# Dealing edges to partitions in blocks of 52, and counting node degrees in the scatter instead of in the maximum pass

**Trace summary.** How to read it: one execution, slowest core, us unless ns; L and a number is a source line. 1 busy time by engine, 2 the same in 40 slices (tenths; PEclk the granted TensorE clock), 3 DMA queues, 4 the chain that set the end, 5 groups by cost and what they waited for, 6 DMA issues and landing times. The chain is left out here.

```text
span 3724.9 us, 88026 instructions
## 1 busy us (share of the span) xinstructions
PE 2668.6 (72%) x19674; PEld 1960.5 (53%) x19675; DVE 2561.5 (69%) x7923; ACT 1605.8 (43%) x4084; POOL 2006.7 (54%) x2354
## 2 busy tenths in 40 slices
PE   2324455555555378888888888888889777779399
PEld 1213333343343278888888888888862222244245
DVE  7735666666666388888888888888867499920601
ACT  2012222222222267777777777777756233210201
POOL 0007777777777788888888888888840000000100
PEclk9966776776776689999999999999989899969697
DMA  9992222222222167777777777777757488747082
GB/s 384 415 373 72 81 80 76 81 80 77 80 80 77 58 177 210 208 210 209 211 208 211 210 210 209 209 210 208 213 188 252 158 296 296 266 181 260 38 333 86
DMA packets 702423, 696.70 MB, mean 187 GB/s; under 512 B 51182, under 2 KB 633536, under 8 KB 692640
## 3 DMA queue, kind: packets, MB, share of 16 engines
q1 hardware_dynamic: 672386, 636.28, 54.5%
q0 software_dynamic: 25792, 54.52, 4.3%
q10 hardware_dynamic: 4190, 5.22, 0.4%
HBM read 340.91 MB, written 354.90 MB: 187 GB/s over the span
## 5 line engine op out<-in xcount | busy, mean ns | idle before, releaser
L893 POOL DMA_INDIRECT sorted_rows<-rows,posi x806 | 778.0, 965 | 338.7 <-issue 313.1
L1173 DVE SCALAR_TENSOR_TENSOR acc<-acc,keep,pm 128x256 f32<-128x256 f32 x1504 | 716.9, 477 | 160.3 <-DMA count_matrices<-acc 117.5
L1004 POOL TENSOR_SCALAR ohs_e<-iota,rt 128x128 f32<-128x128 f32 x1128 | 671.5, 610 | 11.4 <-DMA rt<-sorted_rows 11.4
L841 PE MATMUL s_peq<-sb_w1bb,eT 128*128 128x256 f32 x806 | 353.5, 533 | 436.3 <-ACT eT L708 417.4
L1100 PE MATMUL pm<-ohw_e,ohs_e 128*128 128x128 f32 x3008 | 662.0, 302 | 0.0
L1013 POOL TENSOR_TENSOR hid<-pre_e,excess 128x512 f32<-128x512 f32 x376 | 520.5, 1384 | 236.2 <-ACT excess L1040 236.2
L1106 PE MATMUL px<-PN,dT 128*128 x4512 | 498.0, 219 | 0.2 <-ACT dT L1047 0.2
L1056 ACT ACTIVATE ohw_e<-ohd_e,rt 128x128 f32<-128x128 bf16 x1504 | 474.6, 386 | 0.0
L1100 PEld LDWEIGHTS pm<-ohw_e,ohs_e 128*128 128x128 f32 x3008 | 458.8, 193 | 0.0
L1099 PE MATMUL pm<-ohd_e,ohs_e 128*128 128x128 bf16 x1504 | 333.8, 222 | 153.8 <-DVE acc L1173 140.2
L841 PEld LDWEIGHTS s_peq<-sb_w1bb,eT 128*128 128x128 f32 x806 | 173.6, 266 | 475.9 <-ACT eT L708 468.0
(11 more groups left out here) (299 smaller groups left out, 4434.4 us busy)
## 6 DMA issues: line engine op xcount, KB each, us to landing
count_matrices<-acc SPq DMA_DIRECT2D x1504, 128.0 KB, 2.1
ab<-count_matrices SPq DMA_DIRECT2D x75, 1600.0 KB, 8.0
sorted_rows<-zrow SPq DMA_DIRECT2D x188, 528.0 KB
rt<-sorted_rows SPq DMA_DIRECT2D x376, 264.0 KB, 3.1
arb<-count_matrices SPq DMA_DIRECT2D x25, 1664.0 KB, 6.8
arb<-count_matrices SPq DMA_DIRECT2D x25, 1536.0 KB, 6.4
ef<-in_edge_attr_dram SPq DMA_DIRECT2D x58, 364.0 KB
sorted_rows<-rows,posi POOLq DMA_INDIRECT x806
```

The costliest lines, as they stand in the source:

```text
L841: nc.tensor.matmul(pe_q[:, q % 2, 0:2 * D], eT[:, q % 2, :], w1bb[:], start=True, stop=True).then_inc(s_q, 1)
L893: pool.indirect_dma_start(sortd, bass.IndirectOffsetOnAxis(ap=posi[:, h, c:c + 1], axis=0), rows[:, h, c, :], None).then_inc(s_sc[h], 16)
L1004: last = nc.gpsimd.tensor_scalar(ohs[:, k % BUFS, j, :], iota128[:], rt[:, k, j, D + 1:D + 2], None, ALU.is_equal)
L1173: nc.vector.scalar_tensor_tensor(acc[:, k % SUMS, j, :], before, keep[:, at:at + 1] if isinstance(at, int) else keep[:, ds(at, 1)], pm[:, ...
```

**Starting point.**

| what | value |
|---|---|
| time, median of 3 | 3722.58 us |
| the profiled execution, its own time | 3726.63 us |
| its span in the profile | 3724.9 us |
| clearing of the rows | until 279.9 us (first indirect store), 410 to 415 GB/s |
| scatter stage, 806 indirect stores | 279.9 to 1302.3 us; DMA share 0.25, 77 GB/s |
| edge stage | about 1304 to 2801 us |
| pass for the maximum | 2801.6 to 2937.4 us; PE busy 135.78 us, DVE 93.27 us, ACT 79.48 us |
| DMA in that pass | share 0.66, 239 GB/s |
| granted clock of TensorE | 0.70 in the scatter, 0.99 in the pass for the maximum |

**Task.**

```python
src, dst = edge_index
# layer 0: message per edge, summed by source
h = leaky_relu(concat([h[dst], edge_feats], 1) @ msg_w1 + msg_b1)
aggregated = segment_sum(h @ msg_w2 + msg_b2, src)
# layer 1: attention
e = leaky_relu(s_src[src] + s_dst[dst])
m = segment_max(e, dst)
ex = exp(e - m[dst]); alpha = ex / segment_sum(ex, dst)[dst]
out = segment_sum((rel_table[etype, 0] * alpha)[:, None] * z[src], dst)
# layers 2 and 3: graph convolution and neighbour mean
deg = segment_sum(ones, dst)
```

**Patch.** Edges are dealt to the partitions in blocks of 52: 15 blocks of 128 x 52 edges, and a last one of 26 columns, so that the feature load of a body is one DMA over 128 partitions, with one semaphore per buffer. The index loads follow the same dealing. A third one-hot, of the destination within its tile, is made for each half body; thirteen matmuls against the one-hot of the destination tile count the degrees of 13 columns, into a free piece of the lookups' PSUM bank, and VectorE adds them to the degrees. The two work tiles of the ranks and relation weights become bf16. The column sums of the pass for the maximum, their copies, and the matmuls that turned them go.

```diff
 # first stage, SyncE
-                        av = a[0:(P - 1) * EC].rearrange("(p c) -> p c", c=EC)
-                        sp.dma_start(raw[0:PW, k, :], av[0:PW, :]).then_inc(s_ix, 16)
-                        sp.dma_start(raw[PW:P - 1, k, :], av[PW:P - 1, :]).then_inc(s_ix, 16)
-                        sp.dma_start(raw[P - 1:P, k, 0:ER], a[(P - 1) * EC:E].rearrange("(p c) -> p c", p=1)).then_inc(s_ix, 16)
+                        at = NBLK * P * BC
+                        sp.dma_start(raw[:, k, 0:NBLK * BC].rearrange("p (m c) -> p m c", c=BC),
+                                     a[0:at].rearrange("(m p c) -> p m c", p=P, c=BC)).then_inc(s_ix, 16)
+                        sp.dma_start(raw[0:TP, k, NBLK * BC:EC], a[at:at + TP * TC].rearrange("(p c) -> p c", c=TC)).then_inc(s_ix, 16)
+                        sp.dma_start(raw[TP:TP + 1, k, NBLK * BC:NBLK * BC + TR],
+                                     a[at + TP * TC:E].rearrange("(p c) -> p c", p=1)).then_inc(s_ix, 16)
...
 # scatter
+                ohL = sb2("ohL", [P, 2, CH, P], F16)
-                junkW = sb2("junkW", [P, CH, NREL])
-                junkR = sb2("junkR", [P, CH, P])
+                junkW = sb2("junkW", [P, CH, NREL], BF16)
+                junkR = sb2("junkR", [P, CH, P], BF16)
...
+                def load(eng, m, b):
+                    eav = ea[0:NBLK * P * BC, :].rearrange("(m p c) d -> m p c d", p=P, c=BC)
+                    eng.dma_start(ef[:, b, :, :], eav[ds(m, 1), :, b * K:(b + 1) * K, :].squeeze(0)).then_inc(s_row[b], 16)
...
+                    with sp.Fori(1, NBLK) as m:
                         for b in range(2):
-                            for h in range(2):
-                                sp.wait_ge(s_te, (m * 2 + b - 2) * PAIRS + (MEET + 1, PAIRS)[h])
-                                load(sp, m * 2 + b, b, h)
-                                load_last(sp, m * 2 + b, b, h, CH)
+                            sp.wait_ge(s_te, (m * 2 + b - 1) * PAIRS)
+                            load(sp, m, b)
...
+                        nc.vector.tensor_tensor(ohL[:, h, :, :], iota128[:].unsqueeze(1).to_broadcast([P, CH, P]),
+                                                lo[:, 0, c].unsqueeze(2).to_broadcast([P, CH, P]), ALU.is_equal)
...
                         dve.wait_ge(s_lk, n + 1)
+                        nc.vector.tensor_tensor(DEG[:], DEG[:], lk[:, CH * NT:(CH + 1) * NT], ALU.add)
...
 # scatter, TensorE, first part of the lookups
+                            for c in range(CH):
+                                nc.tensor.matmul(lk[:, CH * NT:(CH + 1) * NT], ohL[:, h, c, :], ohD[:, h, c, :],
+                                                 start=(c == 0), stop=(c == CH - 1), skip_group_check=True)
...
 # pass for the maximum
-                            sp.wait_ge(s_dg, ((i - 1) * R + r) * 2 + 2)
-                    dve.wait_ge(s_dg, 2 * NT)
-                    for c, (a, b) in enumerate(CUTS):
-                        nc.vector.tensor_copy(DG[0:1, a:b], pg[:, c, 0:b - a])
-                            for c, (a, b) in enumerate(CUTS):
-                                last = nc.tensor.matmul(pg[:, c, 0:b - a], ones[:, 0:1],
-                                                        ab[:, r, :, :].rearrange("p q d -> p (q d)")[:, a:b],
-                                                        start=first and r == 0, stop=final and r == R - 1,
-                                                        skip_group_check=True)
...
 # stage after it
-                    for t in range(NT):
-                        last = nc.tensor.matmul(pd[:, t:t + 1], DG[0:1, t * P:(t + 1) * P], ones[0:1, 0:1], start=True, stop=True)
-                    last.then_inc(s_d, 1)
-                    dve.wait_ge(s_d, 1)
-                    nc.vector.tensor_copy(DEG[:], pd[:, 0:NT])
```

More of the change, by code:

```diff
@@ L31 @@
 EC = -(-E // P)
-ER = E - (P - 1) * EC
 NREL = 100
@@ L38 @@
 assert EC % (2 * CH) == 0
+BC = 4 * CH
+NBLK = EC // BC
+TC = EC - NBLK * BC
+assert TC == 2 * CH
+TP, TR = divmod(E - NBLK * P * BC, TC)
 G = 4
@@ L214, in build @@
                 NS = -(-EC // SUB)
-                PW = P - 16
                 CLEARED = TT // ZR * 7 // 10
@@ L380, in _ @@
                     nc.vector.memset(w1bb[:], 0.0).then_inc(s_pd, 1)
-                    nc.vector.memset(raw[:, 2, ER:EC], 0).then_inc(s_pd, 1)
-                    nc.vector.memset(raw[:, 0:2, ER:EC], NP - 1).then_inc(s_pd, 1)
+                    nc.vector.memset(raw[:, 2, NBLK * BC:EC], 0).then_inc(s_pd, 1)
+                    nc.vector.memset(raw[:, 0:2, NBLK * BC:EC], NP - 1).then_inc(s_pd, 1)
                     nc.vector.memset(eps[:], EPS)
@@ L579, in build @@
                 BODIES = NCH // 2
-                PW = P - 16
                 PARTS = ((0,), (1,), (2, 3))
-                ef = sb2("ef", [P, 2, 2, CH, ED])
+                ef = sb2("ef", [P, 2, K, ED])
                 eT = sb2("eT", [2 * ED, 2, P])
@@ L604, in build @@
                 lk = pb2("s_looked", [P, BANK])
-                s_row = [[sem("s_row%d_%d" % (b, h)) for h in range(2)] for b in range(2)]
+                s_row = [sem("s_row%d" % b) for b in range(2)]
                 s_tl = sem("s_tables_in")
@@ L627, in build @@
                 block = ctx.enter_context(nc.Block())
-                efv = [ef[:, b, :, :, :].rearrange("p h c d -> p (h c d)") for b in range(2)]
+                efv = [ef[:, b, :, :].rearrange("p c d -> p (c d)") for b in range(2)]
                 rowv = rows[:].rearrange("p h c w -> p (h c) w")
@@ L651, in _ @@
                         sp.dma_start(zv[ds(n, 1)].squeeze(0), zrow[:].rearrange("p k w -> p (k w)")).then_inc(s_zd, 16)
-                    whole = ER // CH // 2
-                    even = whole // 2 * 2
-                    with sp.Fori(1, even // 2) as m:
+                    with sp.Fori(1, NBLK) as m:
                         for b in range(2):
-                            for h in range(2):
-                                sp.wait_ge(s_te, (m * 2 + b - 2) * PAIRS + (MEET + 1, PAIRS)[h])
-                                load(sp, m * 2 + b, b, h)
-                                load_last(sp, m * 2 + b, b, h, CH)
[L660 to L668, removed]
+                            sp.wait_ge(s_te, (m * 2 + b - 1) * PAIRS)
+                            load(sp, m, b)
+                    sp.wait_ge(s_te, (BODIES - 2) * PAIRS)
+                    at = NBLK * P * BC
+                    sp.dma_start(ef[0:TP, 0, :, :], ea[at:at + TP * TC, :].rearrange("(p c) d -> p c d", c=TC)).then_inc(s_row[0], 16)
+                    sp.dma_start(ef[TP:TP + 1, 0, 0:TR, :], ea[at + TP * TC:E, :].unsqueeze(0)).then_inc(s_row[0], 16)
                 @block.scalar
@@ L673, in _ @@
                     for b in range(2):
-                        for h in range(2):
-                            load(act, b, b, h)
-                            load_last(act, b, b, h, CH)
+                        load(act, 0, b)
                     act.dma_start(keep[:], tilef[0:TT].partition_broadcast(P)).then_inc(s_tl, 16)
@@ L780, in _ @@
                     link(nc.vector.memset(base[:], 0.0))
+                    link(nc.vector.memset(DEG[:], 0.0))
                     begin(0, 0, True)
@@ L844, in step @@
                         for q in range(PAIRS):
[L845 to L848, removed]
+                            if q == 0:
+                                pe.wait_ge(s_row[b], m * 16 + (32 if final else 16))
+                            if q in (0, MEET) and not (first and q == 0):
+                                project(*prev(i, q), first)
                             nc.tensor.matmul(pe_t[:, q % 2, 0:P], efv[b][:, 2 * q * ED:2 * (q + 1) * ED], ident[:], is_transpose=True,
@@ L1499, in build @@
                 un = ctx.enter_context(nc.sbuf_tensor("un", [P, NT, P], F32))
-                pg = ctx.enter_context(nc.psum_tensor("m_pg", [1, len(CUTS), BANK], F32))
                 MXv = MX[:].rearrange("p (q d) -> p q d", q=NT)
@@ L1505, in build @@
                 s_mx = sem("m_max")
-                s_dg = sem("m_degree")
                 s_ago = sem("m_act_passed")
@@ L1577, in build @@
                 tp = ctx.enter_context(nc.psum_tensor("x_tp", [P, 2, BANK], F32))
-                pd = ctx.enter_context(nc.psum_tensor("x_pd", [P, BANK], F32))
                 pr = ctx.enter_context(nc.psum_tensor("x_pr", [2 * NT, BANK], F32))
@@ L1581, in build @@
                 s_r = sem("x_reduced")
-                s_d = sem("x_degrees")
                 s_m = sem("x_rows")
```

**Effect.** New time over old: 1.0055, so slower.

The changed kernel takes 3745.10 us (median of 8 runs, 3741.35 to 3750.19) against 3725.46 us for the kernel before (median of 8 runs as well): a ratio of 1.0055, with a 95% interval of 1.0044 to 1.0066. It is slower by about 20 us, where 42 us less were forecast (3722.6 to 3681). The span of the profiled execution went from 3724.9 to 3742.0 us.

A forecast was written before the change was run, and what follows sets the result against it. GpSimd's indirect stores were taken to set the scatter's pace, TensorE to be last in the pass for the maximum. The sum was 3722.6 - 54 (pass) + 12 (start), about 3681 us, range 3663 to 3704.

The forecast's parts named there:

- The scatter was counted as nothing: Scatter stage: indirect stores set the pace, the added 2.1 us fits VectorE's 2.6 us wait per conversion, so nothing is added.
- The length of the new one-hot: Scatter stage: 1,664 elements a partition, estimated from 591 ns for 416 at 1.9 us a half body.
- The other side that was named: Scatter: one-hot and matmuls wholly in VectorE's loop, 4 us against 2.6 of slack, add 87 us, ending at 3768; slower 0.09.
- The pass for the maximum: Pass for the maximum: without TensorE's end, copies and tiny matmuls it ends near 2898 instead of 2952.3, giving 54 us back.
- The start: Before the first scatter: index loads become about 6,070 small packets instead of 1,155 of 3 KB, about 12 us more.
- the price of a small packet: Index loads at the start: a packet of 208 bytes or less costs 60 ns, a large one 149 ns; 23 us against 11.
- The dealing was counted as free apart from the start: Scatter stage: nothing counted for the feature loads, which have a body's time; only the index loads at the start cost.

**Why the prediction was wrong.**

The main cause: the new one-hot, a VectorE instruction of 1.89 us with two inputs in SBUF, blocks GpSimd's indirect stores, which set the pace of the scatter. The stage went from 1022.4 to 1085.8 us. In it 58 stores began inside a one-hot and were held until it ended, 59.5 us in all. With one of the two inputs read from PSUM instead, and everything else of the change kept, the stage took 1029.2 us and the kernel 3690.31 us instead of 3745.10. So the block costs about 56 us, all that the pass for the maximum gave back (53.6 us), and a little more.

- The scatter was counted as nothing, and this is the step that failed. The reasoning was that GpSimd's stores limit the stage (964 ns and 0.30 us of issue each), that VectorE has 2.6 us of slack a half body, and that 2.1 us more therefore fit. They did fit: VectorE still waited 1.5 us a half body for stores to land, and 0.7 us with the row in PSUM, where 2.6 less 2.1 leaves 0.5. But the added work was charged only to the engine that does it. It also stops the engine that sets the pace: a store that began inside the one-hot ended 0.83 to 0.85 us after the one-hot's end, up to 1.7 us late, with the new dealing and with the old. The profile books this as busy time of the store, so no wait names it. The trace of the kernel before had a sign of it. Its longest store, 1270 ns against a median of 959, began inside a shorter one-hot with two inputs in SBUF:

```profile
388.30 0.59 DVE L739 TENSOR_TENSOR ohF<-iota,tile 128x416 f16<-128x416 f32 x1
388.45 1.27 POOL L893 DMA_INDIRECT sorted_rows<-rows,posi  x1 [0.30 <-issue]
```

- The length of the new one-hot was right, 1.9 us forecast and 1.89 measured, but it does not follow from the row it was read from: by proportion, 591 ns for 416 elements make 2.4 us for 1,664.
- The other side that was named, a slower end through VectorE's loop becoming the limit (87 us more), is not what happened, though the end is slower. Slack in VectorE's loop did not protect GpSimd's stores from being stopped by VectorE.
- The pass for the maximum was right: 54 us forecast, 53.6 measured. TensorE had been the last there, and without its column sums VectorE ran 95.14 us without a break, 3.8 us a tile against the 3.7 read before. The loads kept up with that, at 415 to 431 GB/s in the tail of the pass.
- The start was mis-sized: 12 us forecast for the small packets of the index loads, 2.7 us measured. The term that failed is the price of a small packet, 60 ns. It was the mean of a queue whose packets run from 4 to 6,016 bytes (5.22 MB in 4,190 packets, 1,245 bytes on average). The packets of 208 bytes took 19.5 ns, those of 3,224 bytes that they replace 193.5 ns, not 149, and there were 381 of these, not 1,155. With these numbers the same sum gives 2.8 us.
- The dealing was counted as free apart from the start. Alone it made the kernel slower, by a ratio of 1.0041 (3743.21 us). Its fastest execution shows 3.0 us at the start, 4.2 in the scatter and 2.5 in the stage that reads the sorted rows; that stage is 7 to 9 us longer in the kernels that have both parts of the change (1497.0 to 1499.1 against 1490.1 us). Why, and where the other executions of the dealing alone lose up to 8 us more, stays open. The degree count with its row in PSUM and the old dealing was not run.

The sum with what was measured: 2.7 at the start, 63.4 in the scatter, 6.9 in the stage that reads the sorted rows, less 53.6 in the pass and about 2 elsewhere: the span is 17.1 us longer.

**What to carry to other kernels.**

When GpSimd issues indirect DMAs and sets the pace, an added VectorE instruction must be judged by its operands as well as by VectorE's slack: a long one with two inputs in SBUF stops a store for as long as it runs. Put one operand into PSUM (here a constant row of 128 numbers in a free piece of a bank, worth 55 us of 3745), rather than cut the instruction into pieces back to back, which made it worse. Where a pace-setting instruction's longest time exceeds its median, look at what the other engines run at that moment before adding more of it. And price a packet by packets of its own size, not by the mean of a queue.

**What the runs showed of the hardware.**

- An indirect store that begins while a VectorE instruction of 1.89 us with two SBUF inputs runs stands still until that ends, then needs 0.83 us (58 of 63 stores). A store that begins within 0.02 us of the one-hot's start takes its usual 0.96 us, and the one-hot 1.93 to 1.95 us. With one of the inputs in PSUM no store that begins inside a one-hot of 1.88 us takes more than 0.97 us (77 stores).
- Thirteen such instructions of 281 ns back to back, 2.70 us in all, held 56 of 79 stores until the train's end and 1.00 us beyond, up to 2.90 us for one store. Thirteen of 0.32 us with a read of the accumulator after each held none by more than 0.1 us (174 stores).
- Reading the broadcast row from PSUM cost the one-hot nothing: 1883 ns on average against 1889.
- 5,760 packets of 208 bytes took 19.5 ns of a DMA engine each and 378 of 104 bytes 15.2 ns, in place of 381 of 3,224 bytes at 193.5 ns. By these numbers that is 2.8 us more over 16 engines, and the stage, limited by DMA, took 2.7 us longer.
